# Loading, the norm and the recurrence's weight preparation in one block

**Profile.** How to read it: one execution, slowest core, us unless ns; L and a number is a source line. 1 busy time by engine, 2 the same in 40 slices (tenths; PEclk the granted TensorE clock), 3 DMA queues, 4 the chain that set the end, 5 groups by cost and what they waited for, 6 DMA issues and landing times. The chain is left out here.

```text
span 2993.6 us, 152497 instructions
## 1 busy us (share of the span) xinstructions
PE 2756.2 (92%) x64287; PEld 2502.8 (84%) x64287; DVE 1765.9 (59%) x10034; ACT 2021.5 (68%) x6682; POOL 780.5 (26%) x1353
## 2 busy tenths in 40 slices
PE   0699999999999999999999999995999999888675
PEld 0599999999999999999999999994888888788332
DVE  6555555555555555555555555555777777788115
ACT  4477777777777777777777777773887888455000
POOL 0122222222222222222222222221222221232241
PEclk9999999999999999999999999997999999999677
DMA  6000000000000000000000000001111110111677
GB/s 252 3 4 5 5 5 5 5 4 5 4 5 5 5 5 5 5 5 5 5 5 5 5 5 4 5 5 44 36 37 36 36 37 15 39 43 43 225 269 303
DMA packets 62732, 114.98 MB, mean 38 GB/s; under 512 B 25152, under 2 KB 28800, under 8 KB 61920
## 3 DMA queue, kind: packets, MB, share of 16 engines
q1 hardware_dynamic: 51120, 89.20, 8.5%
q0 software_dynamic: 6400, 9.45, 0.9%
q10 hardware_dynamic: 4528, 6.60, 0.6%
HBM read 78.46 MB, written 25.30 MB: 35 GB/s over the span
## 5 line engine op out<-in xcount | busy, mean ns | idle before, releaser
L575 DVE CUSTOM_DVE_ANT_1 h_parts<-ps_ta,h_parts 128x64 f16<-128x64 f32 x1024 | 230.1, 225 | 660.6 <-ACT ps_ta L495 659.9
L493 ACT ACTIVATE h_parts<-ps_ha,z_undo 128x64 f16<-128x64 f32 x1024 | 318.2, 311 | 318.5 <-PE ps_ha L415 282.0
L415 PE MATMUL ps_ha<-h_parts,w_hi 128*128 128x32 f16 x8192 | 519.5, 177 | 0.1
L415 PE MATMUL ps_ha<-h_parts,w_lo 128*128 128x32 f16 x8192 | 514.9, 176 | 0.0
L415 PE MATMUL ps_hb<-h_parts,w_lo 128*128 128x32 f16 x8192 | 514.8, 176 | 0.0
L415 PE MATMUL ps_hb<-h_parts,w_hi 128*128 128x32 f16 x8192 | 514.5, 176 | 0.0
L415 PEld LDWEIGHTS ps_ha<-h_parts,w_hi 128*128 128x128 f16 x8192 | 395.3, 96 | 62.4 <-issue 52.3
L415 PE MATMUL ps_ha<-h_parts,w_hi_s 128*128 128x32 f16 x8192 | 368.8, 176 | 0.5 <-DVE none L575 0.5
L415 PE MATMUL ps_hb<-h_parts,w_hi_s 128*128 128x32 f16 x8192 | 359.6, 176 | 0.0
L415 PEld LDWEIGHTS ps_hb<-h_parts,w_hi 128*128 128x128 f16 x8192 | 349.9, 96 | 0.0
L415 PEld LDWEIGHTS ps_ha<-h_parts,w_lo 128*128 128x128 f16 x8192 | 349.7, 96 | 0.0
(11 more groups left out here) (278 smaller groups left out, 7878.6 us busy)
## 6 DMA issues: line engine op xcount, KB each, us to landing
w<-in_w SPq DMA_DIRECT2D x32, 1024.0 KB, 8.0
x_sb<-in_x SPq DMA_DIRECT2D x8, 2048.0 KB, 22.9
r_b<-s_ln SPq DMA_DIRECT2D x32, 512.0 KB, 3.6
out_y<-x_sb SPq DMA_DIRECT2D x32, 512.0 KB, 14.3
s_wn<-wn POOLq DMA_DIRECT2D x16, 512.0 KB, 3.0
sm<-rows SPq DMA_DIRECT2D x384, 1.0 KB, 2.0
wn_c<-s_wn ACTq DMA_DIRECT2D x11, 512.0 KB, 9.2
wn_c<-s_wn SPq DMA_DIRECT2D x5, 512.0 KB, 8.5
```

Source lines behind the costliest of these rows:

```text
L415: ins = nc.tensor.matmul(ps_h[half][i][:, p, m % 2, s // 2, :], w[:, k, m * 128:(m + 1) * 128], hx[q][:, k, r, :], start=False, stop=last, ...
L493: nc.scalar.activation(h_hi[p][:, 2 * half:2 * half + 2, s, :], z, ACT.Tanh, scale=z_undo[:, 0:1]).then_inc(hi_ready[half], 1)
L575: nc.vector.tensor_tensor_reduce(h_lo[p][:, 2 * half:2 * half + 2, s, :], h[half][:], h_hi[p][:, 2 * half:2 * half + 2, s, :], H_SCALE, -3 ...
```

**Old kernel.**

- time, median of 3 runs: 2991.74 us (2991.05 to 3003.78)
- the profiled execution's own time: 2995.86 us
- its span: 2993.6 us, mean granted TensorE clock 0.968
- busy in the span: PE 2756.2, DVE 1765.9, ACT 2021.5, POOL 780.5 us
- busy, 0 to 66.5 us (load and norm): PE 0.66, DVE 46.06, ACT 30.95, POOL 6.34 us; DMA 253 GB/s
- busy, 66.5 to 100 us (weights): PE 3.91, DVE 18.47, ACT 2.15, POOL 1.97 us; DMA 61 GB/s

**Reference program.**

```python
# x: (32, 128, 32, 32) f32: B = 32 batches, C = 128 channels, L = 1024 positions
def _gn(v, G=32, eps=1e-5):
    g = v.reshape(B_, G, C_ // G, H_, W_)
    m = jnp.mean(g, axis=(2, 3, 4), keepdims=True)
    s = jnp.var(g, axis=(2, 3, 4), keepdims=True)
    return ((g - m) / jnp.sqrt(s + eps)).reshape(v.shape)
def _L0_conv_ref(x, gamma, beta, w_in, b_in, w_ih, b_ih, w_hh, b_hh, w_out, b_out):
    mean = jnp.mean(x, axis=(0, 2, 3), keepdims=True)
    var = jnp.var(x, axis=(0, 2, 3), keepdims=True)
    xn = (x - mean) * jax.lax.rsqrt(var + BN_EPS)
    xn = xn * gamma[None, :, None, None] + beta[None, :, None, None]
    seq = jnp.transpose(xn, (0, 2, 3, 1)).reshape(B, H * W, C)
    inp = tanhshrink(jnp.einsum('blc,ic->bli', seq, w_in) + b_in)      # 256 wide
    xgate = jnp.einsum('bli,hi->blh', inp, w_ih) + b_ih + b_hh         # 512 wide
    h_new = jnp.tanh(xg + h @ w_hh.T)      # step by step, 1024 steps
    out_seq = jnp.einsum('blh,oh->blo', outputs, w_out) + b_out
x = x + _L0_conv_ref(_gn(x), ...)
t = t + _L1_attn_ref(_ln_t(t), ...)
t = t + _L1_ffn_ref(_ln_t(t), ...)
```

**Modification.** One block for both.

The block `load_and_norm` goes. The weights are queued ahead of x on the same queue; x comes in nine pieces, seven of four batches and two of two. The scales are worked out first, ahead of the statistics, on VectorE, with fewer waits between the steps. The high parts are made by ScalarE, which then scales the weight in place; GpSimd subtracts the high part, and makes the scaled copies and the two tiles of biases. The statistics of each piece are aggregated one piece later, the group norm of the first 28 batches is taken while the last four come in, and the power on 28 columns is separate from that on the last four. ScalarE adds `b_out` to x after its splits and seeds. The scratch of the norm lies in the second half of `h_parts`, and gamma and beta are multiplied with a scale, in place of the factors afterwards.

```diff
-def load_and_norm(nc, d, x_sb, scale_cb, shift_cb):
...
+    CHUNKS = ((0, 4), (4, 8), (8, 12), (12, 16), (16, 20), (20, 24), (24, 28), (28, 30), (30, 32))
+    EARLY = 28
...
+        other = h_parts[:, 1].rearrange("q a k t b -> q (a k t b)").bitcast(F32)
+        stats = other[:, 0:384].rearrange("p (b h s) -> p b h s", h=2, s=6)
+        mv = other[:, 384:448].rearrange("p (b s) -> p b s", s=2)
+        moments, gn = (other[:, i:i + 64].rearrange("p (a b) -> p a b", a=2) for i in (448, 512))
+        group_mean = other[:, 576:704]
+        t1, t2, gr, vm, e2, halves = (other[:, i:i + B] for i in range(704, 896, B))
+        bn = other[:, 896:904]
+        nb_out = other[:, 904:905]
...
-                for dst, name in ((w_hh, "L0_conv_w_hh"), (w_ih, "L0_conv_w_ih"), (w_out, "L0_conv_w_out"),
-                                  (mean_w[:], "c_mean")):
+                for dst, name in ((w_in[:], "L0_conv_w_in"), (w_hh, "L0_conv_w_hh"), (w_ih, "L0_conv_w_ih"),
+                                  (w_out, "L0_conv_w_out")):
                     sp.dma_start(dst, d[name]).then_inc(loaded, 16)
+                for i, (b0, b1) in enumerate(CHUNKS):
+                    sp.dma_start(x_sb[:, b0:b1, :], d["x"][b0:b1].rearrange("b c l -> c b l")).then_inc(x_loaded[i], 16)
...
-                pe.wait_ge(setup, SETUP)
+                pe.wait_ge(consts_ready, CONSTS)
+                pe.wait_ge(scales_ready, 1)
...
+                for n, (b0, b1) in enumerate(((0, EARLY), (EARLY, B))):
+                    pe.wait_ge(moments_ready, n + 1)
+                    nc.tensor.matmul(h[n][:, :, b0:b1], group_mean, moments[:, :, b0:b1]).then_inc(group_ready, 1)
+                pe.wait_ge(splits_ready, SPLITS)
...
-                for dst, name in ((w_in[:], "L0_conv_w_in"), (b_in[:], "L0_conv_b_in"), (gb[:, 0:1], "L0_conv_gamma"),
-                                  (gb[:, 1:2], "L0_conv_beta"), (ws[:], "L1_attn_Ws"), (b_ih[:], "L0_conv_b_ih"),
-                                  (b_hh[:], "L0_conv_b_hh")):
+                for dst, name in ((gb[:, 0:1], "L0_conv_gamma"), (gb[:, 1:2], "L0_conv_beta"), (b_in[:], "L0_conv_b_in"),
+                                  (b_ih[:], "L0_conv_b_ih"), (b_hh[:], "L0_conv_b_hh"), (ws[:], "L1_attn_Ws"),
+                                  (mean_w[:], "c_mean"), (b_out[:], "L0_conv_b_out"), (group_mean, "c_group_mean")):
                     act.dma_start(dst, d[name]).then_inc(loaded, 16)
                 act.dma_start(bs[:], d["L1_attn_bs"].partition_broadcast(B)).then_inc(loaded, 16)
                 act.wait_ge(loaded, 16 * NLOADS)
-                act.wait_ge(setup, SETUP)
+                act.wait_ge(scales_ready, 1)
+                for n, (w, hi, scale) in enumerate(((w_in[:], n_hi, w_scale[:, 0, 5:6]), (w_hh, w_hi, s_all[:, 0:1]),
+                                                                   (w_ih, i_hi, s_in[:, 0:1]), (w_out, o_hi, w_scale[:, 0, 1:2]))):
+                    nc.scalar.activation(hi[:], w, ACT_ID, scale=scale).then_inc(parts_ready, 1)
+                    act.wait_ge(parts_ready, 2 * n + 1)
+                    nc.scalar.activation(w, w, ACT_ID, scale=scale).then_inc(parts_ready, 1)
                 act.wait_ge(bits_set, 1)
+                act.wait_ge(tiles_ready, 2)
                 for n in range(4):
                     act_seed(act, 0, n)
                 act_zseed(act, 0)
+                for i, (b0, b1) in enumerate(CHUNKS):
+                    xs = x_sb[:, b0:b1, :].rearrange("c b l -> c (b l)")
+                    act.wait_ge(stats_done, 2 * b1)
+                    nc.scalar.activation(xs, xs, ACT_ID, bias=b_out[:, 0:1]).then_inc(x_biased, 1)
                 act_xhi(act, 0)
                 act_z(act, 0)
                 act_ihi(act, 0, 0)
...
+                v.memset(mem[:], 0.0).then_inc(consts_ready, 1)
+                v.memset(half_neg[:], -0.5).then_inc(consts_ready, 1)
+                v.memset(one8[:], 1.0).then_inc(consts_ready, 1)
+                v.memset(zeros[:], 0.0).then_inc(consts_ready, 1)
+                v.memset(stat_w[:, 0, :], 1.0 / C).then_inc(consts_ready, 1)
...
+                ch = Chain(dve, w_step)
+                ch.step(v.tensor_tensor(b_g[:], b_ih[:], b_hh[:], ALU.add))
+                ch.step(v.tensor_tensor(ws_c[:], ws[:], ps_y[:, 0:1], ALU.subtract))
+                v.tensor_copy(stat_w[:, 1, :], ws_c[:].to_broadcast([C, 32])).then_inc(consts_ready, 1)
+                dve.wait_ge(w_max, 2)
+                ch.step(v.tensor_scalar(w_abs[:, 3, :], w_abs[:, 1, :], W_FLOOR, None, ALU.max))
+                ch.step(v.tensor_scalar(w_abs[:, 2, :].bitcast(I32), w_abs[:, 3, :].bitcast(I32), 0x7F800000, None,
+                                        ALU.bitwise_and))
+                ch.step(v.reciprocal(w_abs[:, 3, :], w_abs[:, 2, :]))
+                v.tensor_scalar(w_scale[:, 0, :], w_abs[:, 3, :], W_TOP, None, ALU.mult)
+                ch.step(v.tensor_scalar(w_scale[:, 1, :], w_abs[:, 2, :], 1.0 / W_TOP, None, ALU.mult))
+                v.tensor_copy(s_fit[:, 0:1], w_scale[:, 0, 0:1])
+                v.tensor_tensor(s_z[:], w_scale[:, 0, 4:5], w_scale[:, 0, 5:6], ALU.mult)
+                ch.step(v.tensor_tensor(s_fit[:, 1:2], w_scale[:, 0, 2:3], w_scale[:, 0, 3:4], ALU.mult))
+                v.tensor_scalar(s_z_neg[:], s_z[:], -1.0, None, ALU.mult)
+                v.reciprocal(s_z_undo[:], s_z[:])
+                ch.step(v.tensor_tensor(s_all[:], s_fit[:, 0:1], s_fit[:, 1:2], ALU.min))
+                v.tensor_scalar(b_seed[:], b_g[:], s_all[:, 0:1], None, ALU.mult)
+                v.tensor_scalar(b_z[:], b_in[:], s_z[:, 0:1], None, ALU.mult)
+                v.tensor_scalar(gb_s[:], gb[:], w_scale[:, 0, 4:5], None, ALU.mult)
+                v.tensor_tensor(s_xz[:], w_scale[:, 0, 3:4], s_z_undo[:], ALU.mult)
+                v.reciprocal(z_undo[:], s_all[:])
+                v.tensor_tensor(s_in[:], s_all[:], w_scale[:, 1, 3:4], ALU.mult).then_inc(scales_ready, 1)
+
+                nch = Chain(dve, norm_step)
+
+                def aggregate(i):
+                    b0, b1 = CHUNKS[i]
+                    dve.wait_ge(stats_done, 2 * b1)
+                    for b in range(b0, b1):
+                        v.bn_aggr(mv[:, b, :], stats[:, b]).then_inc(aggr_done, 1)
+
+                def moments_of(b0, b1):
+                    dve.wait_ge(aggr_done, b1)
+                    v.tensor_copy(moments[:, 0, b0:b1], mv[:, b0:b1, 0])
+                    nch.step(v.tensor_tensor(t1[:, b0:b1], mv[:, b0:b1, 0], mv[:, b0:b1, 0], ALU.mult))
+                    v.tensor_tensor(moments[:, 1, b0:b1], t1[:, b0:b1], mv[:, b0:b1, 1], ALU.add
+                                    ).then_inc(moments_ready, 1)
+
+                def group_var(n, b0, b1):
+                    dve.wait_ge(group_ready, n + 1)
+                    nch.step(v.tensor_copy(gn[:, :, b0:b1], h[n][:, :, b0:b1]))
+                    nch.step(v.tensor_tensor(t1[:, b0:b1], gn[:, 0, b0:b1], gn[:, 0, b0:b1], ALU.mult))
+                    nch.step(v.tensor_tensor(t1[:, b0:b1], gn[:, 1, b0:b1], t1[:, b0:b1], ALU.subtract))
+                    v.tensor_scalar(t2[:, b0:b1], t1[:, b0:b1], 1e-5, None, ALU.add).then_inc(gvar_ready, 1)
+
+                for i, (b0, b1) in enumerate(CHUNKS):
+                    dve.wait_ge(x_loaded[i], 16)
+                    if i:
+                        aggregate(i - 1)
+                    if b0 == EARLY:
+                        moments_of(0, EARLY)
+                    for b in range(b0, b1):
+                        for half in range(2):
+                            v.bn_stats(stats[:, b, half, :], x_sb[:, b, half * 512:(half + 1) * 512]
+                                       ).then_inc(stats_done, 1)
+                    if b0 == EARLY:
+                        group_var(0, 0, EARLY)
+                aggregate(len(CHUNKS) - 1)
+                moments_of(EARLY, B)
+                group_var(1, EARLY, B)
+                v.tensor_scalar(nb_out, b_out[:], -1.0, None, ALU.mult)
+                nch.step(v.tensor_tensor(vm, mv[:, :, 0], gn[:, 0, :], ALU.subtract))
+                dve.wait_ge(rstd_ready, 2)
+                v.tensor_tensor(vm, vm, gr, ALU.mult)
+                nch.step(v.tensor_tensor(e2, gr, gr, ALU.mult))
+                v.tensor_reduce(bn[:, 0:1], vm, AX_X, ALU.add)
+                nch.step(v.tensor_tensor(e2, e2, mv[:, :, 1], ALU.mult))
+                nch.step(v.tensor_scalar(bn[:, 1:2], bn[:, 0:1], 1.0 / B, None, ALU.mult))
+                v.tensor_tensor(t1, gn[:, 0, :], gr, ALU.mult)
+                nch.step(v.tensor_scalar(t2, vm, bn[:, 1:2], None, ALU.subtract))
+                nch.step(v.tensor_tensor(t2, t2, t2, ALU.mult))
+                nch.step(v.tensor_tensor(e2, e2, t2, ALU.add))
+                nch.step(v.tensor_reduce(bn[:, 4:5], e2, AX_X, ALU.add))
+                v.tensor_scalar(bn[:, 2:3], bn[:, 4:5], 1.0 / B, 1e-5, ALU.mult, ALU.add).then_inc(gvar_ready, 1)
```

(103 more changed lines are left out.)

**Estimate beforehand.** VectorE was taken to bound the start: loads 13 us, scales to 21, statistics to 62, norm to 71, cast near 73 instead of 99.46. The 26 us saved pass through the chain-bound recurrence, giving 2966 us, range 2957 to 2977.

**After the run.** Run time went down by 0.79%.

The changed kernel takes 2972.14 us (median of 5 runs, 2970.97 to 2972.23), the kernel before, run beside it, 2991.74 us (median of 5 runs, 2991.05 to 3003.78). The ratio is 0.9921, with a 95% interval of 0.9897 to 0.9944, so the gain lies between 17 and 31 us. The span of the profiled execution went from 2993.6 to 2970.0 us, 23.6 us, four more than the medians, since the execution of before that was profiled took 2995.86 us.

A forecast was written before the change was run, and what follows sets the result against it.

The forecast's parts named there:

- the start passes to the end one for one: Whole kernel: the recurrence behind the start is untouched, so 26 us saved before ScalarE's cast shortens the kernel by as much.
- VectorE sets the pace: New start: VectorE's chain of scales, statistics and norm bounds it; its first work waits for all fourteen small and weight loads.
- the late start of the statistics isn't caught up: Statistics of x: start about 21 us, take 41.2 us, end at 62 us against 53.7 before; x arrives about as fast.
- the early group: Group norm taken early, during the statistics on VectorE: forecast to add some 1.4 us.
- the landing of the loads: Start of the kernel: all fourteen small and weight loads start at about 1 us and land at 13 us, an estimate.
- the forecast's first input: ScalarE's cast for the recurrence: forecast to move from 99.46 to about 73 us, 26 us saved.
- way to the other side: Loads: small ones crawl between x's packets, land near 47 us; cast near 107, kernel about 3000 us; slower by over 0.5%: 0.02.
- the last power: End of the norm: power on four columns, forecast as an eighth of 5.46 us, 0.7 us.
- The rest of the norm: After the last power, until scale and shift are ready near 71 us: about 4.3 us, against 4.9 before.
- moments, matmul and group variance: Norm of the last four batches, after their statistics: 2.3 us, taken from the kernel before.
- the scales: VectorE, from the landed loads to the finished scales: 8.1 us as before, so statistics start at about 21 us.
- the splits are hidden: Weight splits beside the statistics: about 7 us of ScalarE and an estimated 25 us of GpSimd, ending near 50 us.

**Why the prediction was right in its direction and its order of steps, and 6 us too hopeful at the start.**

**The main cause.** The kernel is 19.6 us faster (2991.74 to 2972.14 us) because the recurrence, which takes the same 1912.6 us in both kernels, gets its first input 20.5 us earlier, at 78.92 instead of 99.46 us. The largest part is the 11.4 us that VectorE spent before on splitting the weights, on tiles and on small things, alone and on the path. ScalarE and GpSimd now do most of this while VectorE takes statistics of x. With the splits put back on VectorE in the new block the first input came at 87.74 us, 8.8 us later, and the ratio to the kernel before rose from 0.992 to 0.996. The second part is a norm that ends sooner after the last statistics (5.6 us), above all because the power on 28 of the 32 columns is taken while the last four batches come in: with one group norm for all 32 batches the first input came 3.6 us later, at 82.55 us, with 5.59 us of waiting for the power. The rest is 2.4 us for the seeds (biases copied ahead into the banks of PSUM) and the clearing of these banks, both now done ahead, and 1.2 us less waiting for loads. It is read from the timelines before and after; no run undid it alone.

**That the start passes to the end one for one held.** The forecast time of 2966 us was 6 us too short, as the first input was forecast 6.2 us too early. From the first input of the recurrence to the last store of the routing's weights `wn`, ahead of the experts, it took between 2667 and 2671 us in all eight traces, taken of six kernels, while that input came anywhere from 71.84 to 105.60 us. Behind it the experts' stage varies by itself: between that store and the first addition of the experts' output into x there lay 162.6 to 174.5 us in the same traces, whose code is the same there, and two traces of the changed kernel alone gave 162.6 and 169.9 us. What makes it vary stays open.

**That VectorE sets the pace held.** It was forecast that the late start of the statistics isn't caught up, and it wasn't. From their start to the last aggregation they needed 43.6 us, against a forecast 42.6 (41.2, and 1.4 for the early group), and VectorE waited for no piece of x in that time. When x was held back by over 8 us, until the small loads had landed, VectorE still never waited for it.

**The step that missed: the landing of the loads.** They were put at 13 us, an estimate without a source; they landed at 18.04 us. That is 5.0 of the 6.2 us by which the forecast's first input (72.7 us by its sum, "near 73") was too early. The forecast named the right mechanism as its way to the other side, small loads that crawl between the packets of x, and priced it with a landing at 47 us. It happened, and cost 7.1 us: with x held back until the small loads were in, they were in at 10.97 us, and the first input came at 71.84 us. The last load, of 0.1 KB, took 12.1 us from issue to landing beside x and 5.0 us without it. On one chip, with six times of each, the median of the kernel with x held back was 6.5 us below the changed kernel's (2970.40 and 2976.91 us), though the two ranges overlap. The Trainium skill, "DMA: Bandwidth & Descriptors", section "Queues, rings and completion order", says that each DMA engine goes round between the queues that have work, a packet at a time; the two landing times agree with that, though no run here shows single turns.

**The small terms.** The statistics took 1.0 us longer than forecast, and the last power 1.4 instead of 0.7 us. The forecast took an eighth of the 5.46 us for 32 columns; the power on four columns took 1.01 us by itself, and 0.3 us went by before it, since the early power on 28 columns, 67.25 to 72.10 us, isn't done when the last four are ready (71.84 us). The rest of the norm took 3.9 instead of 4.3 us, moments, matmul and group variance 1.9 instead of 2.3, the scales 8.3 instead of 8.1.

**That the splits are hidden held; that they ended on time was luck.** They were forecast to end near 50 us and ended at 50.07. But ScalarE took 8.6 us for its parts (27.79 to 36.35) and not about 7, GpSimd took 15 us and not the estimated 25, and GpSimd began at 35.09 us, 6.3 us after the first parts were there. And the hiding is the whole point: in the kernel before, with load and norm left in their own block, the same move of the splits to ScalarE and GpSimd made the first input 6.1 us later and the kernel slower, 1.0017 times (1.0005 to 1.0029).

**What to carry to other kernels.**

Before work goes to a slower engine, look for what the fast engine does meanwhile: the same move lost 6 us where VectorE had nothing left to do, and won 9 us where VectorE had 43 us of statistics that depend on nothing else. Here the order of stages that made the overlap possible decided whether the move paid. And where a long chain starts with "all small loads have landed", count what else is on the way at that time: here, holding back the 16 MB of x by 8 us brought the chain forward by 7 us, since x was needed later than the small loads.

**What the runs showed of the hardware.**

- A load of 0.1 KB on ScalarE's queue needed 12.1 us from issue to landing beside x on the other queue, and 5.0 us with x held back; the 64 KB one before it 12.1 and 5.1 us. For these two what else was under way mattered, and their sizes hardly did.
- GpSimd's first subtraction began 7.44 us after its previous operation in the changed kernel (7.48 us in its second trace) and in the one with only the splits moved, 7.70 us in the one with a single group norm, and 11.01 and 10.46 us in the two traces with x held back. Yet its operands had been ready for 6.3 us in the changed kernel, 4.2 us with only the splits moved and 9.8 us in the first trace with x held back (the in-place scaling of `w_in` ended at 28.84, 84.67 and 21.77 us). Nothing in the view of the engine fills that gap. Where it was off the path it cost nothing; in the kernel with only the splits moved it cost about 0.9 us, since the next subtraction, which starts at 89.53 us, needed parts that ScalarE ended at 88.59 us. The Trainium skill, "GPSIMD Engine Reference", section "Instruction dispatch", says that the first call of freshly loaded code costs about 6 us with no visible instruction. The gaps here look like that, at 7.4 to 11.0 us; that loading is their cause was not shown by a run, and why they are longest with x held back stays open.
- The scaled copy of 128x2048 float16 took 5.42 us on GpSimd and 0.69 us on VectorE, nearly eight times as long; the subtraction of the same size took 4.06 us against 2.35 us for VectorE's scale-and-subtract in one.
- The power on GpSimd took 5.46 us for 32 columns, 4.85 us for 28, 1.01 us for four and 0.55 us for one: about 0.16 us a column on top of some 0.4 us, an estimate from these four. That is why 28 of 32 taken early leave little behind.
